# Three couples of the first pass formed by one-hot matmuls from whole tables instead of row gathers

**Profiler page.** The page is one execution under the profiler, slowest core; times in us unless marked ns, Lnnn a source line. Parts: engine busy times, 40 slices in busy tenths (PEclk is TensorE's granted clock), DMA queues, the critical chain, the costliest instruction groups (busy, mean ns, idle before and its releaser), DMA issues.

```text
span 336.4 us, 7793 instructions
## 1 busy us (share of the span) xinstructions
PE 300.8 (89%) x2496; PEld 179.4 (53%) x2496; DVE 246.9 (73%) x230; ACT 214.6 (64%) x1640; POOL 223.9 (67%) x244
## 2 busy tenths in 40 slices
PE   0148779989999999999999999899979999999997
PEld 0025445555656555666665565444535545667874
DVE  0014546869899999998889999979968999994010
ACT  1000001977997999978794888888968898971011
POOL 5777777777777777777777868897799565610000
PEclk9999999999999999999999999999997999999999
DMA  6512223674324424343434434523331320000000
GB/s 222 212 27 72 50 89 92 202 288 141 107 85 153 152 90 150 99 143 101 140 95 155 138 114 130 153 71 119 98 126 63 127 100 26 3 2 2 0 1 0
DMA packets 15000, 34.80 MB, mean 103 GB/s; under 512 B 4720, under 2 KB 5488, under 8 KB 14960
## 3 DMA queue, kind: packets, MB, share of 16 engines
q1 hardware_dynamic: 9840, 29.06, 25.1%
q0 software_dynamic: 5120, 5.25, 7.0%
HBM read 34.29 MB, written 0.00 MB: 102 GB/s over the span
## 4 chain that ended last, share of the span: by engine, by line
PE 43%; POOL 26%; issue 12%; DVE 11%; ACT 5%; DMA 3%; DVEq 1%
PE psum L622 15%; POOL gathered L454 13%; PE psum L648 9%; PE psum L634 8%; POOL g_prod L469 8%; DVE prod L543 5%; ACT b_prod L510 5%; POOL kept L454 5%; DVE b_prod L555 3%; PE psum L711 2%; DMA gathered<-in_tbl,ids_sb 2%; PE psum L704 2%; PE psum L703 2%; PE psum L705 2%; DVE g_prod L561 2%
## 5 line engine op out<-in xcount | busy, mean ns | idle before, releaser
L510 ACT ACTIVATE b_prod<-b_prod 128x64 f32<-128x64 f32 x800 | 191.7, 242 | 19.2 <-DVE b_prod L555 18.9
L543 DVE TENSOR_TENSOR prod<-psum,e_pairs 128x1024 f32<-128x1024 f32 x124 | 147.9, 1218 | 51.4 <-PE psum L622 51.1
L510 ACT ACTIVATION_READ_ACCUMULATOR b_prod<-b_prod 128x1 f32 x800 | 150.3, 188 | 0.0
L622 PE MATMUL psum<-e_pairs,weights 64*128 64x256 f32 x992 | 130.8, 395 | 6.3 <-DVE prod L543 2.5
L454 POOL DMA_INDIRECT gathered<-in_tbl,ids_sb x112 | 105.8, 945 | 33.8 <-issue 33.7
L622 PEld LDWEIGHTS psum<-e_pairs,weights 64*128 64x128 f32 x992 | 94.9, 191 | 49.5 <-issue 40.2
L634 PE MATMUL psum<-weights,e_pairs 64*128 64x512 f32 x304 | 79.6, 615 | 1.8 <-DVE g_prod L561 1.8
L469 POOL TENSOR_TENSOR g_prod<-g_prod 128x1024 f32<-128x1024 f32 (+4 forms) x65 | 66.7, 1026 | 20.6 <-DVE g_prod L561 16.3
L648 PE MATMUL psum<-prod,sel_sb 128*32 128x256 f32 x992 | 65.7, 386 | 4.3 <-DVE prod L543 4.3
L555 DVE TENSOR_TENSOR b_prod<-psum,kept 128x1024 f32<-128x1024 f32 x48 | 58.4, 1217 | 3.3 <-PE psum L634 3.2
L491 ACT COPY e_pairs<-psum 128x256 f32<-128x256 f32 (+1 forms) x27 | 12.7, 471 | 68.2 <-PE psum L604 68.2
(11 more groups left out here) (37 smaller groups left out, 105.4 us busy)
## 6 DMA issues: line engine op xcount, KB each, us to landing
weights<-in_chunks SPq DMA_DIRECT2D x50, 512.0 KB
g_prod<-in_w SPq DMA_DIRECT2D x4, 512.0 KB, 7.0
gathered<-in_tbl,ids_sb POOLq DMA_INDIRECT x112, 2.7
kept<-in_tbl,ids_sb POOLq DMA_INDIRECT x32, 2.5
e_pairs<-in_w SPq DMA_DIRECT2D x1, 512.0 KB
kept_last<-in_tbl,ids_sb POOLq DMA_INDIRECT x16, 2.6
ids_sb<-in_idx SPq DMA_DIRECT2D x1, 80.0 KB, 1.9
ident_sb<-in_ident SPq DMA_DIRECT2D x1, 64.0 KB, 1.9
```

The costliest lines, as they stand in the source:

```text
L510: last = nc.scalar.activation(part, part, ACT.Copy, accum_out=to)
L543: nc.vector.tensor_tensor(prod[:, f % PROD_RING].rearrange("q o j b -> q j o b"), u, e, ALU.mult)\
L622: last = nc.tensor.matmul(psum[:, item_bank(n) + o, HALF * j:HALF * (j + 1)], weights[rows, ring, at + P * j:at + P * (j + 1)], e_pairs[ro ...
```

**Timings so far.**

| quantity | value |
|---|---|
| time, median of 3 runs | 337.05 us (337.04 to 337.11) |
| profiled execution, its own time / its span | 338.23 us / 336.4 us |
| busy PE, DVE, ACT, POOL | 300.8, 246.9, 214.6, 223.9 us |
| mean granted TensorE clock | 0.995 |
| PE busy in 0:10, 10:20, 20:30, 30:40, 40:50 us | 0.00, 1.98, 7.60, 7.75, 7.74 us |
| PE busy in 50:60, 60:70, 70:80, 80:100 us | 9.18, 8.01, 10.00, 19.70 us |
| DVE busy in 20:30, 30:40, 80:100, 250:300 us | 2.45, 4.75, 19.01, 48.35 us |

**Reference program.**

```python
# inputs: ids (512, 40), tbl_k (rows_k, 64), param (64, 780, 64)
e = jnp.stack([tbl_0[ids[:, 0]], ..., tbl_39[ids[:, 39]]], axis=1)   # 512 x 40 x 64
p, q = e[:, rowidx], e[:, colidx]                                    # the 780 pairs i < j
z = jnp.einsum('bie,fie,bif->bi', p, param, q)
h = jnp.concatenate([z, dense_ctx], axis=1)                          # 512 x 796
h = jnp.maximum(h @ W_top1 + b_top1, 0.0)
h = jnp.maximum(h @ W_top2 + b_top2, 0.0)
y = h @ W_top3
```

**Patch.** The six fields 0, 6, 8, 12, 20 and 23 are put in places 8 to 13, so that they are couples 4, 5 and 6 (`HOT`). In the first pass these three couples are no longer gathered, which leaves out 12 of the 160 indirect DMAs. Their six tables come whole, padded to 1,024 rows, in three loads (each 128 partitions x 1,024 floats). TensorE spreads the ids over the partitions (`spread_ids`, 4 transposes of a broadcast column for each couple), VectorE compares them with the row numbers (6 comparisons of 128x2048 elements, which give the one-hot columns), and TensorE multiplies 8 blocks of 128 table rows by the columns for each field (`select_rows`, 16 matmuls of 128 rows x 64 columns by 256 for each couple). The other couples come in the order 0, 2, 1, 3, 7, ...; the first five groups of step "T" are 0, 4, 2, 5, 6, all ahead of the first item, and items are sorted by when their last couple comes. The comparisons stand ahead of all of VectorE's products. The second pass gathers all its couples; its items are in the new order too. Some host-side and naming edits are cut.

```diff
+HOT, HOT_ROWS = (4, 5, 6), 1000
+HOT_BLOCKS = -(-HOT_ROWS // P)
+HOT_FIELDS = (0, 6, 8, 12, 20, 23)
+ORDER = [0, 4, 2, 5, 6, 1, 3] + list(range(7, COUPLES))
+RANK = {c: r for r, c in enumerate(ORDER)}
+FIELD = [k for k in range(FIELDS) if k not in HOT_FIELDS]
+FIELD[2 * HOT[0]:2 * HOT[0]] = HOT_FIELDS
...
+B_RANGES, G_RANGE = [(14, 97), (2, 96)], (0, 96)
...
     total, items, come, bs, gs = len(f) + len(b) + len(g), [], 0, 0, 0
     for at in range(total):
-        if even(at, gs, len(g), *G_RANGE) and g[gs][1][0] <= come + 2:
+        if even(at, gs, len(g), *G_RANGE) and RANK[g[gs][1][0]] <= come + 2:
             items.append(g[gs])
             gs += 1
-        elif even(at, bs, len(b), *B_RANGES[p]) and b[bs][1][0] <= come + 6 * p:
+        elif even(at, bs, len(b), *B_RANGES[p]) and RANK[b[bs][1][0]] <= come + 6 * p:
             items.append(b[bs])
             bs += 1
         else:
             items.append(f.pop(0))
-        come = max(come, last_couple(items[-1]))
+        come = max([come] + [RANK[c] for c in couples_of(items[-1])])
     return items
-def last_couple(item):
-    return max(max(s[:2]) for s in item[1]) if item[0] == "F" else item[1][0]
+def couples_of(item):
+    if item[0] == "F":
+        return {c for slot in item[1] for c in slot}
+    c, m, x = item[1]
+    return {c, m + x, m + x + 2} if item[0] == "X" else {c}
 LISTS = [items_of_a_pass(p) for p in range(PASSES)]
...
+FIRST_GROUPS, EARLY_GROUPS = 5, 12
 GROUP_OF = {c: g for g, cs in enumerate(GROUPS) for c in cs}
...
-    first = ITEMS * (n // ITEMS)
-    return GROUP_OF[COUPLES * (n // ITEMS) + max(last_couple(ALL[x]) for x in range(first, n + 1))]
+    p = n // ITEMS
+    return max(GROUP_OF[COUPLES * p + c] for x in range(ITEMS * p, n + 1) for c in couples_of(ALL[x]))
...
-RING_COUPLES = [c for c in range(PASSES * COUPLES) if not rows_kept(c)]
-KEPT_COUPLES = [c for c in range(PASSES * COUPLES) if rows_kept(c)]
+GATHERED = [c for c in ORDER if c not in HOT] + list(range(COUPLES, PASSES * COUPLES))
+RING_COUPLES = [c for c in GATHERED if not rows_kept(c)]
+KEPT_COUPLES = [c for c in GATHERED if rows_kept(c)]
...
-        while groups < len(GROUPS) and group_at(min(n + 1, ALL_ITEMS - 1) if STARVED <= groups < EARLY_GROUPS else n) >= groups:
-            if groups < STARVED:
-                steps += [("S", x) for x in SUMS[done:taken]]
-                done = taken
+        while groups < FIRST_GROUPS or groups < len(GROUPS) and groups <= group_at(
+                min(n + 1, ALL_ITEMS - 1) if groups < EARLY_GROUPS else n):
             steps.append(("T", groups))
...
         kept = sb("kept", [P, BT, 2 * KEPT * EMB])
         kept_last = sb("kept_last", [P, PASS_BT, 2 * (KEPT_LAST - KEPT) * EMB])
...
+        hot_sb = b_prod[:].rearrange("p x o j f -> p x (o j f)")
+        def hot_columns(j, o):
+            if j % 2 == 0:
+                return e_pairs[:, HOT_BLOCKS * o:HOT_BLOCKS * (o + 1), batch_half(1)]
+            return g_prod[:].rearrange("p (h x) d o f -> p h (x d o f)", h=2)[:, o].rearrange("p (r b) -> p r b", b=HALF)
         psum = ctx.enter_context(nc.psum_tensor("psum", [P, 8, BATCH], f32))
         MLP_LOADS = 4
...
             for c in range(ALL_CHUNKS):
                 if c >= WEIGHT_RING:
                     sp.wait_ge(u_done, LAST_USE[c - WEIGHT_RING] + 1)
+                elif c == 2:
+                    sp.wait_ge(kept_in[0], 16 * 2 * PASS_BT)
                 sp.dma_start(weights[:, c % WEIGHT_RING, :], chunks[c]).then_inc(weights_in[c % WEIGHT_RING], 16)
                 if c == 0:
+                    for j in range(len(HOT)):
+                        sp.dma_start(hot_sb[:, j, :], hot_tables[:, j, :]).then_inc(hot_in[j], 16)
                     sp.dma_start(sel_sb[:], sel).then_inc(sel_in, 16)
                 if c == 9:
+                    sp.wait_ge(transposed, max(GROUP_OF[x] for x in HOT[1::2]) + 1)
                     for x in range(W1_CHUNKS):
                         sp.dma_start(w1_raw[:, x, :], w1[:, x, :]).then_inc(w1_in[x], 16)
                 if c == WEIGHT_RING:
...
@@ -525,7 +564,22 @@
         @block.vector
         def _(dve):
-            nc.vector.memset(psum[:, Z_BANK, z_region(OF["X"][0])], 0.0).then_inc(z_fresh, 1)
+            for n in ZEROED:
+                if not [x for x in BLOCK_ENDS if x < n and kind(x) == kind(n)]:
+                    nc.vector.memset(psum[:, Z_BANK, z_region(n)], 0.0).then_inc(z_fresh, 1)
+            dve.wait_ge(ids_in, 16)
+            nc.vector.tensor_copy(hot_ids[:], ids_sb[:, 0:PASS_BT, 2 * HOT[0]:2 * HOT[-1] + 2]).then_inc(hot_ids_done, 1)
+            dve.wait_ge(ident_in, 16)
+            for j in range(len(HOT)):
+                dve.wait_ge(hot_spread, j + 1)
+                if j >= 2:
+                    dve.wait_ge(transposed, GROUP_OF[HOT[j - 2]] + 1)
+                for o in range(2):
+                    ids_of = psum[:, 2 * j, HALF * o:HALF * (o + 1)].rearrange("q (r b) -> q r b", r=1)
+                    rows = ident_sb[:, P:P + HOT_BLOCKS].rearrange("q (r b) -> q r b", b=1)
+                    nc.vector.tensor_tensor(hot_columns(j, o), ids_of.to_broadcast([P, HOT_BLOCKS, HALF]),
+                                            rows.to_broadcast([P, HOT_BLOCKS, HALF]), ALU.is_equal)\
+                      .then_inc(hot_done, 1)
             for what, n in STEPS:
                 if what == "M" and kind(n) in "FX":
                     f, p = count(n) - 1, n // ITEMS
...
         def _(pe):
+            def spread_ids(j):
+                for o in range(2):
+                    for i in range(PASS_BT):
+                        last = nc.tensor.transpose(psum[:, 2 * j, HALF * o + P * i:HALF * o + P * (i + 1)],
+                                                   hot_ids[:, i, 2 * j + o:2 * j + o + 1].to_broadcast([P, P]),
+                                                   ident_sb[:, 0:P])
+                last.then_inc(hot_spread, 1)
+            def select_rows(n):
+                j = HOT.index(GROUPS[n][0])
+                if n:
+                    pe.wait_ge(e_done, n)
+                pe.wait_ge(hot_in[j], 16)
+                pe.wait_ge(hot_done, 2 * (j + 1))
+                for r in range(HOT_BLOCKS):
+                    for o in range(2):
+                        at = EMB * (HOT_BLOCKS * o + r)
+                        last = nc.tensor.matmul(psum[EMB * o:EMB * (o + 1), E_BANK, 0:HALF], hot_sb[:, j, at:at + EMB],
+                                                hot_columns(j, o)[:, r, :], start=(r == 0), stop=(r == HOT_BLOCKS - 1),
+                                                skip_group_check=True)
+                last.then_inc(transposed, 1)
             def transpose_group(n):
-                if n == 0:
-                    pe.wait_ge(ident_in, 16)
-                else:
+                if n:
                     pe.wait_ge(e_done, n)
                 for at, c in enumerate(GROUPS[n]):
                     arrived, times = rows_sem(c)
                     pe.wait_ge(arrived, 16 * 2 * PASS_BT * times)
                     for i, rows in enumerate(rows_of(c)):
...
-                    last = nc.tensor.transpose(psum[:, E_BANK, P * at:P * (at + 1)], part, ident_sb[:])
+                    last = nc.tensor.transpose(psum[:, E_BANK, P * at:P * (at + 1)], part, ident_sb[:, 0:P])
                 last.then_inc(turned, 1)
             at_end = [n for what, n in STEPS[STEPS.index(("S", SUMS[-1])):] if what == "C"]
+            pe.wait_ge(ident_in, 16)
+            pe.wait_ge(hot_ids_done, 1)
+            for j in range(len(HOT)):
+                assert STEPS.index(("T", GROUP_OF[HOT[j]])) < STEPS.index(("M", j))
+                spread_ids(j)
             for what, n in STEPS:
-                if what == "T":
+                if what == "T" and GROUPS[n][0] in HOT:
+                    select_rows(n)
+                elif what == "T":
                     transpose_group(n)
                 elif what == "M" and kind(n) in "FX":
                     multiply_pairs_out(n)
...
     rows = np.full(2 * W1_CHUNKS * P, PAIRS + DENSE)
+    fields = [x[f"tbl_{f}"] for f in FIELD]
+    hot = np.zeros((2 * len(HOT), HOT_BLOCKS * P, EMB), np.float32)
+    hot[:, :HOT_ROWS] = fields[2 * HOT[0]:2 * HOT[-1] + 2]
+    hot = hot.reshape(len(HOT), 2, HOT_BLOCKS, P, EMB).transpose(3, 0, 1, 2, 4).reshape(P, len(HOT), -1)
     def put(slot, k, m, z_rows):
         part = slice(EMB * (k % 2), EMB * (k % 2 + 1))
         for h in range(2):
             j = 2 * m + h
             if j != k:
-                pair = pair_index(min(j, k), max(j, k))
-                chunks[part, slot, EMB * h:EMB * (h + 1)] = (param if j < k else swapped)[:, pair, :]
+                low, high = sorted((FIELD[j], FIELD[k]))
+                pair = pair_index(low, high)
+                chunks[part, slot, EMB * h:EMB * (h + 1)] = (param if FIELD[k] == high else swapped)[:, pair, :]
                 assert rows[z_rows[h]] in (PAIRS + DENSE, pair)
```

(37 more changed lines are left out.)

**Outcome.** Change in run time: -4.1%.

The changed kernel takes 323.69 us (median of 4 runs, 323.35 to 324.12) against 337.08 us (337.04 to 338.85), a ratio of 0.9591 with a 95% interval of 0.9558 to 0.9624. Every ratio here leaves out runs in a slower state, more than 1.5% above the fastest run of the same kernel; that concerns two of the ten runs of one experiment, whose median is given over all ten. The forecast was 332.5 us with a range of 328.5 to 336.8: the direction was right, the gain of 13.4 us was three times the 4.5 us forecast.

What follows compares the result with a forecast made beforehand. Until 70 us gathers were taken to bound TensorE, then TensorE's dense work. Selections ending at 28 to 33 us plus 33 us dense reach the 68.75 us state 2 to 7 us earlier, less a little: 332.5 us, range 328.5 to 336.8.

Steps and rivals of the forecast that it cites:

- a later first item: Head of first pass: selecting three couples delays TensorE's first item from 20.53 us to 28 to 29, or 33 us.
- two fields' matmuls run side by side: Selection on TensorE: two fields share the array, so a couple's 16 matmuls take 3.4 us at the full rate.
- the strongest way to a slower kernel: Head: fields' matmuls do not overlap, 3.4 us or more added per selection, about 340 us; chance of slower 0.13.
- VectorE's comparisons: Head, VectorE: 2048 elements take about 2.3 us per comparison, 4.6 us for a hot couple; the third couple's end near 24 us.
- the slow rate: TensorE's first items: matmuls run slower there, so one couple's 16 selection matmuls take about 6.8 us instead of 3.4.
- 33 us of dense work: First pass after the first item: TensorE needs 33 us to the state of 68.75 us, reaching it at 62 to 67.
- the plain case: Head: the third couple's selection ends at 28 to 29 us, and dense work starts from there.
- the case with everything cold: Head: with everything cold, the third couple's selection ends at 33 us instead of 28 to 29.
- 13 us of idle time: TensorE between 20.53 and 68.75 us: some 35 us of work in 48.2 us, the slack being all that can be won.
- starvation of rows: Before 70 us: TensorE waits for GpSimd's gathers; 12 fewer bring couple 7 about 15 us earlier and end it.
- a little: Deduction for the changed order, taken off the 2 to 7 us gained; no separate size given.
- all that follows 70 us dense: After 70 us: TensorE is busy nearly throughout, 1.41 us an item against VectorE's 1.22, and this remainder just moves up.

**Why the kernel became 13.4 us faster, and why the prediction missed by so much.**

**The main cause.** The kernel won 13.4 us (337.08 to 323.69) from two things that the diff does and that have little to do with each other. About 8 us come from the start of the first pass, where 12 gathers fewer *and* a new rule for the order of steps act together; about 5 us (4 to 6, by run and by measure) come from one constant of the second pass, the range over which the items of kind G (their products are summed by GpSimd) are spread.

**The start: two limits side by side.** In the first 60 us of the kernel before, the rows of a couple needed 5.0 us of GpSimd (four gathers, 1.25 us from one to the next), and TensorE's own order of steps also needed 5.06 us for a couple, because ahead of each transpose it summed every product so far, a flush (two waits of 0.46 and 0.49 us for VectorE), and behind it waited another 0.5 us for ScalarE's copy. With the 12 gathers left out and nothing in their place the kernel took 335.86 us, ratio 0.9919 (0.9888 to 0.995); with only the new rule, which drops the flush and transposes one item ahead, 338.4 us, ratio 0.999 (0.995 to 1.003), and TensorE waited for rows instead, 3.43 us in one place and 1.77 us in another. With both, 328.85 us, ratio 0.9748 (0.9713 to 0.9783). From the other side, the changed kernel with the old flush put back took 329.32 us, 5.6 us more. This is what shows the cause: neither part is worth more than 2.3 us without the other, and together they bring 8.2. By the start of the 100th item each alone is 1.3 us ahead of the kernel before, both together 9.4, and the changed kernel 9.4.

**The selection is free where it stands.** The prediction took 12 gathers (15 us of GpSimd) out and put a later first item against that. It rightly held that two fields' matmuls run side by side: 32 matmul records of 256 columns took 3.67 us, against 3.4 forecast, so the strongest way to a slower kernel, selections twice as long and some 340 us, did not happen. The Trainium skill, page "TensorEngine Tiling (Array Packing)", section "Available Configurations", lists two tiles of 128 rows by 64 columns. The Trainium skill, page "TensorEngine Tiling (Array Packing)", section "Key Properties", says that different tiles can load weights and multiply in parallel; the 3.67 us agree, for one after the other would have cost 3.4 us or more on top by the prediction's estimate. VectorE's comparisons were 2.25 us each (2.3 forecast). The first item started at 26.90 us. In the kernel with both edits and no selection at all it started at 24.98 us, since it had to wait for gathers of the fourth couple, and by the 24th item the two stood at 60.17 and 60.13 us. The selection fills time in which TensorE had few rows in any case. It ends 1.9 us later than they come, and 1.4 us of that are made up at once: the first 24 matmul records of the items took 2.86 us behind the selections, and 4.25 us where no selection had run before them.

**The first item was forecast too late.** The prediction had it at 28 to 29 us, or 33 if the slow rate lasted; it was 26.9. Couple 0 came at 11.35 us and not 12.35 (11.30 to 11.37 in three profiles with the change, 12.25 to 12.83 in five without; the change also holds back the third chunk of weights until these rows are in, which was not tried apart). The first selection took 5.27 us instead of 6.8, and the third comparisons ended at 22.4 us instead of 24. That differs by execution: in the changed kernel with the narrow range the first selection took 6.19 us and the first item started at 27.84 us. The next term, 33 us of dense work up to the state that the kernel before reaches at 69.1 us (the 24th item), was right: 60.13 - 26.90 = 33.2 us. So that state came 9.0 us earlier, where the prediction had 2 to 7, and the lead was still 9.4 us at the 100th item. The step that failed here is the start of the first item, by 1 to 2 us against the plain case and 6 against the case with everything cold; the gain of 9.0 us is 2 us above the best of the range.

**The reason given for the idle time was wrong.** The prediction counted 13 us of idle time of TensorE between its first item (20.53 us) and the transpose of couple 11 (68.75 us), said that starvation of rows was all of it, and that fewer gathers end it. Of these 13 us, 1.6 were a wait for a gather: the one at 68.75 us. From 20 to 61.2 us TensorE waited 4.3 us for VectorE's products, 1.9 us for ScalarE's copies and 1.5 us more with no releaser in the profile, and for no DMA; some 3 us were no wait at all but slow matmuls (the first 32 records of items took 7.0 us, and 4.0 at the later rate). That could be read from the profile before: its waits at 39.02 and 41.48 us are for ScalarE and VectorE. Up to 66 us the gathers were the second limit behind this one, not the one that held TensorE. That the first pass gained as much as was forecast, and 2 us more, was luck: the change also rewrites the rule of the order, to which the prediction gave no term. By the same reasoning the kernel with the gathers left out was expected at 324 to 328 us, and it took 335.86.

**The second pass was left out of the sum.** The prediction counted the new order of later items as "a little" lost; it gained about 5 us. With only the range of the G items changed from 0 to 90 to 0 to 96, the kernel before fell to 332.7 us, ratio 0.9827 (0.9795 to 0.9859), and the changed kernel with that range set back rose by 4.9 us to 328.55 (3.7 us if each is measured against the kernel before on its own chip). The mechanism stands in the chain that ended last: from 199 to 250 us of the kernel before it runs through GpSimd's folds (its sums of the G products) and twice through eight gathers of 1.25 us in a row between two folds, while VectorE waits up to 3.2 us for a free one of the four buffers of G products and TensorE then 1.78 us for VectorE. With the wider range the G items come later and the gathers stand one fold earlier in GpSimd's static order (the two were not tried apart, so which of them did it stays open), and TensorE's waits late in the second pass fall from 4.5 to 1.3 us in the kernel with that edit alone. This is the larger of the two misses: it alone lifts the gain from the forecast 4.5 us to some 9.5. The profile before told of it, in the shares of the chain that ended last by line:

```profile
PE psum L622 15%; POOL gathered L454 13%; PE psum L648 9%; PE psum L634 8%; POOL g_prod L469 8%; DVE prod L543 5%; ACT b_prod L510 5%; POOL kept L454 5%; DVE b_prod L555 3%; PE psum L711 2%; DMA gathered<-in_tbl,ids_sb 2%; PE psum L704 2%; PE psum L703 2%; PE psum L705 2%; DVE g_prod L561 2%
```

GpSimd's folds into `g_prod`, which run only in the second pass, were 8% of the chain, while the prediction called all that follows 70 us dense.

**A part of it is the clock.** After that wait, at 251.77 us, 8 matmul records took 3.30 us, and the granted clock of 250 to 260 us was 0.83, so part of that stretch ran at the lower of the clock's two levels, 1.2 GHz instead of 2.4. In the changed kernel with the narrow range the same wait of 1.78 us came, the clock stayed at 1.00, and the same 8 records took 2.26 us. The dip thus cost about 1.0 us there and 0.4 us in the next eight (1.51 against 1.13), inside the 5.4 us that the wider range brought to the kernel before. What decides whether it comes is not shown. The 13 runs of the kernel before on one chip had a mean granted clock of 0.987 to 0.999, the 4 with the wide range alone 0.995 to 1.000. The Trainium skill, page "TensorE: Matmul & The Clock Gate", section "What's actually happening", knows the same two levels, 1.2 and 2.4 GHz.

**What to carry to other kernels.**

When a stretch is slow, list every wait that ends in it, not only the resource that is busy: here the gathers allowed TensorE a couple every 5.0 us and its own static order one every 5.06 us, and to take one away brought 2.3 us or none, both 8.2. The waits in the profile name only the limit in front: here VectorE and ScalarE, and the gathers only once those waits were gone. Work that replaces a late transfer can be free if it ends about when TensorE's next wait would have ended: here it ended 1.9 us later, and by the 10th item nothing of that was left. In a diff, a single changed number in a schedule is to be priced like new code: one constant was worth about 5 of the 13 us.

**What the runs showed of the hardware that was not expected.**

- The rate of TensorE's matmuls and the granted clock in the rows do not agree in the first 30 us. In the kernel before, 8 matmul records at 20.53 us took 2.08 us, twice what later ones take, while the granted clock of 20 to 30 us stands at 1.00; in the kernel with only the new rule of the order, after an idle time of 3.43 us, 8 such records took 2.08 us too, and the granted clock of 34 to 38 us stands at 0.52. The Trainium skill, page "TensorE: Matmul & The Clock Gate", section "Seeing it yourself", warns that these events have been unreliable; the first pair of numbers agrees with that.
- A short wait in the middle of dense work can be followed by slow matmuls: 1.78 us idle, then 3.30 us, with a granted clock of 0.83 over those 10 us, for 8 records that took 2.26 us after the same wait in the changed kernel with the narrow range, where the clock stayed at 1.00.
- A gather of the kernel before, issued while the 16 DMA engines were 0.83 busy (60 to 70 us), landed 6.83 us after its start at 61.79 us, against a median of 2.4 us for the gathers into the ring in the first 70 us. The first gather of the kernel, at 2.93 us with the engines 0.73 busy (0 to 10 us), took 6.39 us. In the changed kernel the profile has no landing for the gathers issued from 55 to 75 us; TensorE waited for none of them up to 66 us.
